# Routing in a mixture-of-experts kernel: each expert's first slot tile with its weights read in place, and the features of slot tile 0 made without a gather

## The chip, the cores and the metric

The kernel runs on one core of a Trainium2 chip. The metric is the device time of one execution in microseconds (us). The engines are TensorE (PE in the profile), VectorE (DVE), ScalarE (ACT), GpSimd (POOL) and SyncE (SP, which only issues transfers). Each engine works through its own queue in program order; the queues meet only at semaphores.

## The reference, cut to what matters

```python
x = x + cross_attention(layernorm(x), ctx)         # 32 batches x 32 queries, 257 keys, 16 heads
x = x + gated_mixing(layernorm(x))                 # neighbour mixing with a sigmoid gate
# the part that matters here: 1024 tokens, D = 128, E = 8 experts, top 2 of them, F = 512
h = layernorm(x)
logits = h @ gate_kernel                           # (1024, 8)
weights, chosen = top_k(logits, 2); weights = softmax(weights)
for each (token, choice): y = (silu(h @ w0[e]) * (h @ w1[e])) @ wo[e],  e = chosen[token, choice]
x = x + sum over the two choices of weights * y
```

## The kernel before

The attention and mixing stages take the first 140 us. The rest is the expert stage. The 2048 (token, choice) pairs are sorted by expert into slots; the slots form 23 slot tiles of 128 (`SLOT_TILES`), and each tile belongs to one expert alone. Unused slots name an empty row.

**Routing.** DVE marks each token's two experts (`pick`, and their sum `chosen`). PE turns `chosen` into counts for each expert and into ranks within the expert (L956 to L962). DVE then works out, in one chain of small instructions (L1327 to L1352), how many tiles an expert has, the first tile of it, and the tile and the place in the tile of every pair. From these it makes two sets of one-hot matrices, `in_tile` (which of 23 tiles, L1354) and `at_slot` (which of 128 places, times the row's number, L1360), sixteen of each, one for each 128 tokens and choice. DVE makes twelve of the `at_slot` matrices and ACT the last four (L701, L707). Sixteen small products on PE (L974) give `slot_row`, the table row of every slot; DVE converts it (L1365).

**Gathers.** POOL waits for `slot_row` and gathers tile after tile from the table in device memory (L560, indirect DMA). Six gathers are issued first; each later one is issued behind a scatter of an output tile (L574). The table holds, for each pair, the token's 128 normalised features, its weight and its number; SP writes it (L354) while the routing runs.

**The loop over slot tiles.** For tile s, PE transposes the gathered rows (`turn_slots`, L986), ACT copies the result to `slot_ft` (L717), PE makes the gate half and the up half (`half_hidden(s, 0)` and `half_hidden(s, 1)`, L997, four products of 128x128 each; the profile counts two instructions for an f32 product), ACT applies Silu (L739), DVE multiplies (L1425), PE projects back (`project`, L1007), and DVE weighs the output (L1408) and POOL scatters it. The queue order on PE is `half_hidden(s, 0)`, `turn_slots(s+1)`, `half_hidden(s, 1)`, `project(s-1)`. The weights of the tile's expert are first copied into `w01_now` by ACT (gate half, `gate_weights`, L725) and DVE (up half, `up_weights`, L1387), since a tile's expert is known only at run time. The last two tiles are not scattered but added by products with one-hot matrices `late_at` (L1018) to the residual, which two 512-column products (L979) put into two banks beforehand.

Of the kernel before, what the change touches and what calls it, by code (L numbers as in the profile page):

```python
# [71 lines left out]
ACT_SETS = 4  # L72
# [7 lines left out]
def build(nc, x, ctx_keys, ctx_last, weights, mix_back, vectors, rows, gate, w01, wo, out):  # L80
    with ExitStack() as stack:
# [3 lines left out]
        def sem(name):  # L85
# [75 lines left out]
        minus_row = sb("minus_row", [128, TOPK, NT])  # L161
        slot_apart = sb("slot_apart", [128, ACT_SETS, 128], F16)

        row_back = sb("row_back", [128, TOPK, NT])
        slot_nos = sb("slot_nos", [128, 128], F16)
        in_tile = sb("in_tile", [128, TOPK * NT, SLOT_TILES], F16)
        at_slot = sb("at_slot", [128, TOPK * NT, 128], F16)
# [85 lines left out]
        in_tile_ready, at_slot_ready, slot_row_done, slot_row_ready = (  # L253
            sem(n) for n in ("in_tile_ready", "at_slot_ready", "slot_row_done", "slot_row_ready"))
        slot_in_tile_ready, slot_apart_ready, act_at_slot_ready = (
            sem(n) for n in ("slot_in_tile_ready", "slot_apart_ready", "act_at_slot_ready"))
# [35 lines left out]
        logits_bank = (bank[2], bank[3], bank[4])  # L292
# [78 lines left out]
        def _(pool):  # L371
# [46 lines left out]
            def expert_constants():  # L418
# [22 lines left out]
                pool.iota(minus_row[:], [[TOK, TOPK], [128, NT]], base=-TABLE_ROWS, channel_multiplier=1,  # L441
# [121 lines left out]


# [26 lines left out]
        def _(act):  # L591
# [106 lines left out]
            act.wait_ge(consts_ready, 11)  # L698
            act.wait_ge(slot_in_tile_ready, 1)
# [3 lines left out]
            last.then_inc(slot_apart_ready, 1)  # L703
            act.wait_ge(slot_apart_ready, 1)
            for n in range(ACT_SETS):
                t = slice(NT - ACT_SETS + n, NT - ACT_SETS + n + 1)
                last = act.activation(at_slot[:, TOPK * NT - ACT_SETS + n, :], slot_apart[:, n, :], ACT.Relu,  # L707
                                      scale=minus_row[:, TOPK - 1, t], bias=row_back[:, TOPK - 1, t])
            last.then_inc(act_at_slot_ready, 1)

# [8 lines left out]
            def gate_weights(s):  # L719

                expert = act.value_load(tile_expert[0:1, s:s + 1], min_val=0, max_val=E - 1)
                if s >= 2:

                    act.wait_ge(gate_half_done, s - 1)
                act.activation(w01_now[s % 2][:, 0, :], w01_sb[:, bass.ds(expert, 1), 0, :].rearrange("p e f -> p (e f)"),  # L725
                               ACT.Copy).then_inc(gate_w_ready, 1)

            act.wait_ge(expert_in, 32 * E)
            act.wait_ge(tile_expert_ready, 1)
            gate_weights(0)  # L730
            slot_features(0)
            for s in range(SLOT_TILES):
# [7 lines left out]
                if s + 1 < SLOT_TILES:  # L740
                    gate_weights(s + 1)
# [3 lines left out]
        def _(pe):  # L745
# [206 lines left out]

            pe.wait_ge(chosen_ready, 1)
            pe.wait_ge(consts_ready, 11)
# [4 lines left out]
            pe.matmul(bank[6][:, 0:NT * E], before[:], chosen[:].rearrange("p t e -> p (t e)"),  # L959
                      start=True, stop=False, skip_group_check=True)  # L960
            for t in range(1, NT):
                last = pe.matmul(bank[6][:, t * E:NT * E], ones[:],  # L962
                                 chosen[:, 0:NT - t, :].rearrange("p t e -> p (t e)"),
                                 start=False, stop=(t == NT - 1), skip_group_check=True)
# [3 lines left out]
            pe.wait_ge(in_tile_ready, 1)  # L968
            for n in range(TOPK * NT):
                if n % NT == 0:  # L970
                    pe.wait_ge(at_slot_ready, n // NT + 1)
                elif n == TOPK * NT - ACT_SETS:
                    pe.wait_ge(act_at_slot_ready, 1)
                last = pe.matmul(bank[5][:, 0:SLOT_TILES], at_slot[:, n, :], in_tile[:, n, :],  # L974
                                 start=(n == 0), stop=(n == TOPK * NT - 1))
            last.then_inc(slot_row_done, 1)

            for n in range(2):
                pe.matmul(bank[(4, 6)[n]][:], ident[:], x2_tok[:, half_tiles(n), :].rearrange("p t d -> p (t d)"),  # L979
                          start=True, stop=False, skip_group_check=True)  # L980
# [7 lines left out]
            def half_hidden(s, m):  # L988
# [3 lines left out]
                pe.wait_ge((gate_w_ready, up_w_ready)[m], s + 1)  # L992
                if s >= 2:

                    pe.wait_ge((silu_ready, hid_ready)[m], s - 1)
                for c in range(FC):
                    last = pe.matmul(bank[2 * m + s % 2][:, tile(c)], w01_now[s % 2][:, m, tile(c)], slot_ft[s % 2][:],  # L997
# [3 lines left out]
            def project(s):  # L1001
# [4 lines left out]
                for c in range(FC):  # L1006
                    last = pe.matmul(bank[5][:, 0:D], hid_ft[s % 2][:, c, :],  # L1007
                                     wo_sb[:, bass.ds(expert[s], 1), c, :].rearrange("p e d -> p (e d)"),
# [13 lines left out]
            pe.wait_ge(tile_expert_ready, 1)  # L1022
# [7 lines left out]
            load_expert(0)  # L1030
            turn_slots(0)
            for s in range(SLOT_TILES):

                half_hidden(s, 0)
                if s + 1 < SLOT_TILES:
# [4 lines left out]
                if s >= 1:  # L1040
                    project(s - 1)
# [7 lines left out]
        def _(dve):  # L1049
# [259 lines left out]
            dve.wait_ge(consts_ready, 11)  # L1309
# [10 lines left out]
            def later(ins):  # L1320
# [6 lines left out]
            squared = later(dve.tensor_tensor(square[:], bank[7][:, 128:128 + E].unsqueeze(2).to_broadcast(ee),  # L1327
                                              tile_starts[:].unsqueeze(1).to_broadcast(ee), ALU.is_gt))
            picked = later(dve.tensor_tensor(
                pick_rank[:], pick[:],  # L1330
                bank[6][:, 0:NT * E].rearrange("p (t e) -> p t e", e=E).unsqueeze(1).to_broadcast(cte), ALU.mult))
            dve.wait_ge(dve_step, squared)
            counted = later(dve.tensor_reduce(n_tiles[:], square[:], AX.X, ALU.add))
# [10 lines left out]
            dve.wait_ge(dve_step, placed)  # L1344
            picked = later(dve.tensor_tensor(pick_rank[:], pick[:],
                                             first_tile[:].unsqueeze(1).unsqueeze(1).to_broadcast(cte), ALU.mult))
            dve.wait_ge(dve_step, ranked)
            dve.scalar_tensor_tensor(out=slot_in_tile[:], in0=rank_tile[:], scalar=-128.0, in1=rank_of[:],
                                     op0=ALU.mult, op1=ALU.add).then_inc(slot_in_tile_ready, 1)
            dve.wait_ge(dve_step, picked)  # L1350
            own(dve.tensor_reduce(first_of[:], pick_rank[:], AX.X, ALU.add))
            own(dve.tensor_tensor(slot_tile[:], first_of[:], rank_tile[:], ALU.add))  # L1352
            ne = [128, TOPK, NT, SLOT_TILES]
            dve.tensor_tensor(in_tile[:].rearrange("p (c t) s -> p c t s", c=TOPK),  # L1354
                              slot_tile[:].unsqueeze(3).to_broadcast(ne),
                              tile_no[:].unsqueeze(1).unsqueeze(1).to_broadcast(ne), ALU.is_equal).then_inc(in_tile_ready, 1)
            dve.wait_ge(slot_in_tile_ready, 1)
            for c in range(TOPK):
                for t in range(NT - ACT_SETS * c):
# [110 lines left out]
```

## Time and profile before

| what | value |
|---|---|
| median of 3 runs | 233.45 us (233.0 to 234.27) |
| the profiled execution's own time | 232.03 us |
| its span, first to last instruction | 230.0 us |
| PE busy | 207.2 us, 90% |
| DVE, ACT, POOL busy | 153.9, 143.3, 125.1 us |
| mean granted TensorE clock | 0.974 of 2.4 GHz |

The span is what the views show, from 0 to 230.0 us; 2.0 us lie around it. A share of busy time is a mean over stages with different limits, so the stage that the change touches is read by itself. Durations in the rows are in us unless they are called ns.

### The profile page before, as it was taken

How to read it: one execution, taken by the hardware profiler on the slowest of the kernel's cores; microseconds unless marked ns; L12 is line 12 of the kernel's file. 1: busy time of each engine (PE TensorE's matmuls, PEld its weight loads, DVE VectorE, ACT ScalarE, POOL GpSimd, SP SyncE). 2: the span in 40 equal slices, each digit the busy share in tenths (PEclk: the TensorE clock that was granted, in tenths of full speed). 3: DMA queues.
4: the chain of work that ended last, by engine and by line, in shares of the span. 5: the costliest groups of instructions: out<-in, count | busy, mean ns of one | idle time of the engine just before them, and what ended most of it. 6: DMA issues, size and time to landing. Idle time of an engine off the chain costs nothing.

```text
span 230.0 us, 6419 instructions
## 1 busy us (share of the span) xinstructions
PE 207.2 (90%) x2093; PEld 172.6 (75%) x2093; DVE 153.9 (67%) x516; ACT 143.3 (62%) x440; POOL 125.1 (54%) x259
## 2 busy tenths in 40 slices
PE   6789999999999999999986985289999999999980
PEld 6568778767777776877773963148999999999880
DVE  2789869778686977778678587835555566655802
ACT  2498888888889888978975455524545444444300
POOL 2665474665747564462435742073777777774313
PEclk9999999999999999999999999569999999999998
DMA  6788134060512910000000005311111111132053
GB/s 186 286 289 296 59 70 165 0 231 0 179 55 42 340 34 3 1 4 0 4 3 0 4 0 140 47 33 40 42 43 46 38 48 49 42 45 42 2 185 91
DMA packets 12817, 18.30 MB, mean 80 GB/s; under 512 B 1903, under 2 KB 8435, under 8 KB 12786
## 3 DMA queue, kind: packets, MB, share of 16 engines
q1 hardware_dynamic: 10946, 14.77, 20.2%
q0 software_dynamic: 1408, 2.58, 5.1%
q10 hardware_dynamic: 432, 0.54, 0.7%
q8 instruction: 18, 0.29, 0.5%
q14 instruction: 13, 0.11, 0.2%
HBM read 14.20 MB, written 4.01 MB: 79 GB/s over the span
## 4 chain that ended last, share of the span: by engine, by line
PE 77%; DVE 8%; DMA 6%; POOL 3%; issue 2%; ACT 2%; POOLq 1%; SPq 0%; ACTq 0%; DVEq 0%
PE bank L997 17%; PE bank L816 12%; PE bank L806 10%; PE bank L788 8%; PE bank L848 8%; PE bank L1007 8%; PE bank L790 6%; DMA pt_sb<-planes 2%; PE bank L825 2%; DMA vec_sb<-vectors 2%; PE bank L986 1%; DMA slot_sb<-table,slot_row 1%; DVE at_slot L1360 1%; DMA planes<-y_sb,y_row 1%; DVE neg_max L1150 1%
## 5 line engine op out<-in xcount | busy, mean ns | idle before, releaser
L656 ACT ACTIVATE p_sb<-bank,neg_max 128x257 f32<-128x257 f32 x128 | 59.1, 474 | 15.8 <-DVE neg_max L1150 15.8
L1150 DVE TENSOR_REDUCE neg_max<-bank 128x1 f32<-128x257 f32 x128 | 46.6, 418 | 6.4 <-PE bank L806 6.0
L997 PE MATMUL bank<-slot_ft,w_now 128*128 128x128 f32 x368 | 47.6, 276 | 0.9 <-ACT w_now L725 0.6
L997 PEld LDWEIGHTS bank<-slot_ft,w_now 128*128 128x128 f32 x368 | 44.6, 192 | 1.4 <-issue 0.7
L665 ACT ACTIVATE pt_sb<-bank 128x512 f32<-128x512 f32 x64 | 35.0, 612 | 0.6 <-PE bank L816 0.6
L501 POOL TENSOR_TENSOR o_half<-o_masked 128x64 f32<-128x64 f32 x32 | 10.2, 318 | 44.2 <-DVE o_masked L1179 44.2
L816 PE MATMUL bank<-ident,p_sb 128*128 128x128 f32 x256 | 33.2, 273 | 0.0
L560 POOL DMA_INDIRECT slot_sb<-table,slot_row x23 | 22.5, 980 | 16.7 <-DVE slot_row L1365 10.0
L574 POOL DMA_INDIRECT planes<-y_sb,y_row x21 | 24.2, 1152 | 13.6 <-DVE slot_meta L1379 7.7
L816 PEld LDWEIGHTS bank<-ident,p_sb 128*128 128x128 f32 x256 | 29.0, 141 | 0.3 <-issue 0.3
L717 ACT ACTIVATE slot_ft<-bank 128x128 f32<-128x128 f32 x23 | 6.4, 278 | 33.4 <-PE bank L986 33.4
L1425 DVE TENSOR_TENSOR hid_ft<-silu_sb,bank 128x512 f32<-128x512 f32 x23 | 15.8, 688 | 16.5 <-PE bank L997 16.5
L656 ACT ACTIVATION_READ_ACCUMULATOR p_sb<-bank,neg_max 128x1 f32 x128 | 25.9, 203 | 0.0
L806 PE MATMUL bank<-kv_sb,qbd_sb 32*128 32x257 f32 x256 | 24.0, 427 | 1.1 <-DVE kv_sb L1162 0.7
L1007 PE MATMUL bank<-wo_sb,hid_ft 128*128 x184 | 24.3, 275 | 0.0
L1007 PEld LDWEIGHTS bank<-wo_sb,hid_ft 128*128 128x128 f32 x184 | 22.4, 192 | 0.0
L788 PE MATMUL bank<-ctx_sb,w_sb 128*128 128x256 f32 x64 | 22.3, 429 | 0.0
L1162 DVE TENSOR_TENSOR kv_sb<-bank,kv_bias 128x512 f32<-128x512 f32 x32 | 21.8, 683 | 0.0
L848 PE MATMUL bank<-pt_sb,kv_sb 128*32 128x128 f32 x512 | 21.3, 279 | 0.6 <-DVE keys_part L1204 0.6
L790 PEld LDWEIGHTS bank<-w_sb,ctx_sb 128*128 128x128 f32 x128 | 19.3, 191 | 1.7
L790 PE MATMUL bank<-w_sb,ctx_sb 128*128 128x128 f32 x128 | 19.4, 274 | 0.0
L806 PEld LDWEIGHTS bank<-kv_sb,qbd_sb 32*128 32x128 f32 x256 | 11.1, 182 | 9.5 <-issue 7.2
(195 smaller groups left out, 317.9 us busy)
## 6 DMA issues: line engine op xcount, KB each, us to landing
w_sb<-w SPq DMA_DIRECT2D x8, 512.0 KB, 4.7
ctx_sb<-ctx_keys SPq DMA_DIRECT2D x7, 512.0 KB, 4.1
wo_sb<-wo SPq DMA_DIRECT2D x8, 256.0 KB, 5.1
planes<-zero_rows SPq DMA_DIRECT2D x2, 512.0 KB, 6.7
pt_sb<-planes SPq DMA_DIRECT2D x4, 256.0 KB, 4.8
table<-rows_tok SPq DMA_DIRECT2D x4, 195.0 KB
out<-norm_tok SPq DMA_DIRECT2D x2, 256.0 KB, 2.3
x_tok<-x SPq DMA_DIRECT2D x1, 448.0 KB, 4.9
```

Source lines behind the costliest of these rows:

```text
L560: pool.indirect_dma_start(slot_sb[s % SLOT_BUFS][:], None, table, bass.IndirectOffsetOnAxis(slot_row[:, s:s + 1], 0)).then_inc(slot_in[s % ...
L574: pool.indirect_dma_start(planes, bass.IndirectOffsetOnAxis(y_row[s % Y_BUFS][:], 0), y_sb[s % Y_BUFS][:], None, bounds_check=last_row, oo ...
L656: act.activation(p_sb[b % 2][:, g, :], s_bank[g][:, 0:SKV], ACT.Exp, bias=neg_max[b % 2][:, g:g + 1], accum_out=sum_last[:, 0, b, g:g + 1] ...
L665: act.activation(pt_sb[b % 2][:, t, :], pt_bank[t][:], ACT.Copy).then_inc((pt0_ready, pt1_ready)[t], 1)
L788: pe.matmul(kv_bank[:, 0:KEYS], w_sb[:, W_K], ctx[:, k, :], start=True, stop=True)
L790: last = pe.matmul(kv_bank[:, KEYS + 128 * t:KEYS + 128 * (t + 1)], ctx[:, k, tile(t)], w_sb[:, W_V], start=True, stop=True)
L806: pe.matmul(s_bank[g][:, 0:SKV], qbd_sb[b // BPT % 2][rows, b % BPT, :, :].rearrange("p j q -> p (j q)"), kv_sb[b % KV_BUFS][rows, 0, :], ...
L816: last = pe.transpose(pt_bank[t][:, tile(g)], p_sb[b % 2][:, g, tile(t)], ident[:])
L848: last = pe.matmul(o_bank[SQ * g:SQ * (g + 1), 0:128], kv_sb[b % KV_BUFS][:, 1, 128 * t + SQ * g:128 * t + SQ * (g + 1)], pt_sb[b % 2][:, ...
L997: last = pe.matmul(bank[2 * m + s % 2][:, tile(c)], w01_now[s % 2][:, m, tile(c)], slot_ft[s % 2][:], start=True, stop=True)
L1007: last = pe.matmul(bank[5][:, 0:D], hid_ft[s % 2][:, c, :], wo_sb[:, bass.ds(expert[s], 1), c, :].rearrange("p e d -> p (e d)"), start=(c ...
L1150: dve.tensor_reduce(neg_max[b % 2][:, g:g + 1], s_bank[g][:, 0:SKV], AX.X, ALU.max, negate=True).then_inc(max_ready, 1)
```

## The change

- The order of slot tiles changes: tiles 0 to 7 are the first tiles of experts 0 to 7, always, and tiles 8 to 22 take what overflows. For tiles 0 to 7 the expert is then known when the program is built, so PE reads the gate, up and output weights straight from `w01_sb` and `wo_sb`. `gate_weights` and `up_weights` run for tiles 8 to 22 alone.
- The features of slot tile 0 come without a gather. DVE makes `early_rank` (the rank of a token in expert 0, moved by -4096 for a token that chose it). POOL makes eight one-hot matrices from it, one for each 128 tokens (one `tensor_scalar` each, 128x128 f32, into `late_at[0]`). PE multiplies each with the token features and sums them up in bank 7 (`early_features`). Tile 0 is still gathered as well, for its weights and token numbers.
- The queue order on PE becomes: first residual product, counts and ranks, second residual product, `early_features(0)`, `half_hidden(0, 0)`, the sixteen `slot_row` products (`name_slots`), `half_hidden(0, 1)`, `turn_slots(1)`, and then the loop from tile 1.
- DVE's routing chain gets `early_rank`, `end_tile` (first tile plus 7 less the expert's number), `overflow`, a product with it, and a last sum with the expert's number. The row's number moves from `at_slot` to a new tile `row_in_tile`, made by one more product. DVE makes all sixteen `at_slot`, each now with one comparison; ACT's four and their helpers go.
- The ranks lie in bank 7, the last group's logits in bank 0, and the first six gathers are as before behind POOL's eight new instructions.

```diff
+            pool.wait_ge(early_rank_ready, 1)
+            for t in range(NT):
+                pool.tensor_scalar(late_at[0][:, t, :], far_slot_nos[:], early_rank[:, t, 0:1], None, ALU.is_equal
+                                   ).then_inc(early_at_ready[0], 1)
             pool.wait_ge(table_stored, 16 * (TOPK * len(GROUPS) + 1))
             pool.wait_ge(slot_row_ready, 1)
...
-            for n in range(ACT_SETS):
-                last = act.activation(slot_apart[:, n, :], slot_nos[:], ACT.Abs, scale=-1.0,
-                                      bias=slot_in_tile[:, TOPK - 1, NT - ACT_SETS + n:NT - ACT_SETS + n + 1])
...
-            gate_weights(0)
-            slot_features(0)
+            slot_features(0)
...
-                if s + 1 < SLOT_TILES:
+                if E <= s + 1 < SLOT_TILES:
                     gate_weights(s + 1)
...
+            keep_sum(0)
             pe.wait_ge(chosen_ready, 1)
...
+            keep_sum(1)
+            def early_features(s):
+                for t in range(NT):
+                    pe.wait_ge(early_at_ready[s], t + 1)
+                    last = pe.matmul(bank[7][:, 0:128], rows_tok[:, t, 0, 0:D], late_at[s][:, t, :],
+                                     start=(t == 0), stop=(t == NT - 1))
+                last.then_inc(slot_turned, 1)
+            def name_slots():
+                pe.wait_ge(row_in_tile_ready, 1)
+                for n in range(TOPK * NT):
+                    if n % NT == 0:
+                        pe.wait_ge(at_slot_ready, n // NT + 1)
+                    last = pe.matmul(bank[5][:, 0:SLOT_TILES], at_slot[:, n, :], row_in_tile[:, n, :],
+                                     start=(n == 0), stop=(n == TOPK * NT - 1))
+                last.then_inc(slot_row_done, 1)
...
-                pe.wait_ge((gate_w_ready, up_w_ready)[m], s + 1)
+                if s >= E:
+                    pe.wait_ge((gate_w_ready, up_w_ready)[m], s - E + 1)
+                weights_now = w01_sb[:, s, m, :] if s < E else w01_now[s % 2][:, m, :]
...
-            turn_slots(0)
-            for s in range(SLOT_TILES):
+            early_features(0)
+            half_hidden(0, 0)
+            name_slots()
+            half_hidden(0, 1)
+            turn_slots(1)
+            pe.wait_ge(slot_row_ready, 1)
+            for s in range(1, SLOT_TILES):
...
+            dve.scalar_tensor_tensor(out=early_rank[:], in0=chosen[:, :, 0:EARLY], scalar=-float(FAR), in1=rank[:, :, 0:EARLY],
+                                     op0=ALU.mult, op1=ALU.add).then_inc(early_rank_ready, 1)
...
+            placed = later(dve.tensor_tensor(end_tile[:], first_tile[:], seven_less[:], ALU.add))
...
+            ranked = later(dve.tensor_scalar(overflow[:], rank_tile[:], 0, None, ALU.is_gt))
...
+            own(dve.tensor_tensor(first_of[:], first_of[:], rank_tile[:], ALU.add))
+            own(dve.tensor_tensor(first_of[:], first_of[:], overflow[:], ALU.mult))
+            own(dve.tensor_tensor(slot_tile[:], first_of[:], top_at[:, :, 0:TOPK].rearrange("p t c -> p c t"), ALU.add))
...
+            dve.tensor_tensor(row_in_tile[:].rearrange("p (c t) s -> p c t s", c=TOPK),
+                              in_tile[:].rearrange("p (c t) s -> p c t s", c=TOPK),
+                              row_back[:].unsqueeze(3).to_broadcast(ne), ALU.mult).then_inc(row_in_tile_ready, 1)
...
-                for t in range(NT - ACT_SETS * c):
-                    last = dve.tensor_scalar(at_slot[:, NT * c + t, :], slot_nos[:], slot_in_tile[:, c, t:t + 1],
-                                             row_back[:, c, t:t + 1], ALU.is_equal, ALU.mult)
+                for t in range(NT):
+                    last = dve.tensor_scalar(at_slot[:, NT * c + t, :], slot_nos[:], slot_in_tile[:, c, t:t + 1], None,
+                                             ALU.is_equal)
```

## Rows read from the trace of the kernel before

**Rows 1.** The page's part 1: busy time of each engine.
```profile
PE 207.2 (90%) x2093; PEld 172.6 (75%) x2093; DVE 153.9 (67%) x516; ACT 143.3 (62%) x440; POOL 125.1 (54%) x259
```

**Rows 2.** Busy time by stretch: stretch, length, busy and (instructions) per engine, clock, DMA.
```profile
142.90:153.10 10.20, 4.90 (x31) 2.04 (x27) 6.89 (x32) 3.65 (x10) 2.49 (x3) 0.50 0.31 48
153.10:157.00 3.90, 2.96 (x23) 2.62 (x23) 1.53 (x5) 1.56 (x4) 2.99 (x4) 1.00 0.28 57
157.00:217.00 60.00, 60.00 (x539) 59.96 (x538) 36.35 (x110) 28.91 (x64) 41.20 (x39) 1.00 0.18 40
```

**Rows 3.** The chain that ended last: start, length, what, from the slot rows on.
```profile
148.50 0.40 PE bank L974 x8
...
148.92 0.19 DVE slot_row L1365
...
149.15 0.85 issue
150.00 2.78 DMA slot_sb<-table,slot_row
...
153.65 1.16 PE bank L997 x8
...
156.38 1.13 PE bank L997 x8
...
161.30 0.89 PE bank L1007 x8
...
164.09 0.89 PE bank L1007 x8
```

**Rows 4.** The timeline of the same stretch: start, length, engine, line, operation.
```profile
142.58 0.35 PE L956 MATMUL bank<-chosen,ones 128*128 128x8 bf16 x8 [1.91 <-DVE chosen L1315]
...
144.36 0.29 DVE L1345 TENSOR_TENSOR pick_rank<-pick,first_tile 128x128 f32<-128x128 f32 x1
...
145.01 0.17 DVE L1352 TENSOR_TENSOR slot_tile<-first_of,rank_tile 128x16 f32<-128x16 f32 x1
145.22 0.54 DVE L1354 TENSOR_TENSOR in_tile<-slot_tile,tile_no 128x368 f16<-128x368 f32 x1
145.68 2.76 DVE L1360 TENSOR_SCALAR at_slot<-slot_nos,slot_in_tile,row_back 128x128 f16<-128x128 f16 x12
...
148.73 3.76 PE L979 MATMUL bank<-x_tok,ident 128*128 128x512 f32 x4
...
151.55 0.96 POOL L560 DMA_INDIRECT slot_sb<-table,slot_row  x1 [0.30 <-issue]
...
154.07 0.20 DVE L1379 COPY slot_meta<-slot_sb 128x2 f32<-128x2 f32 x1 [1.05 <-DMA slot_sb<-table,slot_row]
```

**Rows 5.** Groups of instructions by form: count, busy us, mean ns of one.
```profile
L403 POOL TENSOR_SCALAR norm_tok<-x_tok,mean_var,rstd 128x128 f32<-128x128 f32 x4 | 3.2, 798 | 0.1
L470 POOL TENSOR_TENSOR x_tok<-x_tok,row_sb 128x128 f32<-128x128 f32 x8 | 3.6, 454 | 0.0
L464 POOL COPY mix_sb<-w_sb 128x128 f32<-128x128 f32 x1 | 0.3, 297 | 0.0
L1360 DVE TENSOR_SCALAR at_slot<-slot_nos,slot_in_tile,row_back 128x128 f16<-128x128 f16 x12 | 2.8, 308 | 0.0
L1080 DVE TENSOR_SCALAR rows_tok<-x_tok,mean_var,rstd 128x128 f32<-128x128 f32 x2 | 0.6, 345 | 0.0
L1133 DVE TENSOR_SCALAR kv_bias<-kv_bias,vec_sb 128x256 f32<-128x256 f32 x1 | 0.4, 356 | 3.4 <-DMA vec_sb<-vectors 3.4
L1397 DVE TENSOR_SCALAR z_ft<-token_no,late_token 128x1024 f32<-128x1024 f32 x1 | 0.8, 753 | 0.0
```

**Rows 6.** POOL beside DVE: the timeline at 120 us, and a POOL group by form.
```profile
120.27 0.69 DVE L1217 TENSOR_TENSOR scale_rows<-scales,query_ident 128x512 f32<-128x512 f32 x1
120.31 1.55 POOL L512 TENSOR_TENSOR scale_rows<-scales,query_ident 128x512 f32<-128x512 f32 x1 [1.41 <-DVE scales L1188]
...
L487 POOL TENSOR_TENSOR qbd_sb<-q_ft,head_mask 128x512 f32<-128x512 f32 x7 | 7.3, 1042 | 1.6 <-DVE q_ft L1128 1.6
```

More of the change, by code:

```diff
@@ L160, in build @@
         slot_in_tile = sb("slot_in_tile", [128, TOPK, NT])
-        minus_row = sb("minus_row", [128, TOPK, NT])
-        slot_apart = sb("slot_apart", [128, ACT_SETS, 128], F16)
+        early_rank = sb("early_rank", [128, NT, EARLY])
+        far_slot_nos = sb("far_slot_nos", [128, 128])
+        seven_less = sb("seven_less", [128, E])
+        overflow = sb("overflow", [128, TOPK, NT])
         row_back = sb("row_back", [128, TOPK, NT])
@@ L958, in _ @@
             last.then_inc(ranks_done, 1)
-            pe.matmul(bank[6][:, 0:NT * E], before[:], chosen[:].rearrange("p t e -> p (t e)"),
+            pe.matmul(ranks, before[:], chosen[:].rearrange("p t e -> p (t e)"),
                       start=True, stop=False, skip_group_check=True)
             for t in range(1, NT):
-                last = pe.matmul(bank[6][:, t * E:NT * E], ones[:],
+                last = pe.matmul(ranks[:, t * E:NT * E], ones[:],
                                  chosen[:, 0:NT - t, :].rearrange("p t e -> p (t e)"),
@@ L1006, in project @@
                 for c in range(FC):
-                    last = pe.matmul(bank[5][:, 0:D], hid_ft[s % 2][:, c, :],
-                                     wo_sb[:, bass.ds(expert[s], 1), c, :].rearrange("p e d -> p (e d)"),
+                    rows = wo_sb[:, s, c, :] if s < E else wo_sb[:, bass.ds(expert[s], 1), c, :].rearrange("p e d -> p (e d)")
+                    last = pe.matmul(bank[5][:, 0:D], hid_ft[s % 2][:, c, :], rows,
                                      start=(c == 0), stop=(c == FC - 1))
@@ L1039, in _ @@
                 half_hidden(s, 1)
-                if s >= 1:
-                    project(s - 1)
+                project(s - 1)
                 if s > STORED:
@@ L1344, in _ @@
             dve.wait_ge(dve_step, placed)
+            placed = later(dve.tensor_tensor(end_tile[:], first_tile[:], seven_less[:], ALU.add))
+            dve.wait_ge(dve_step, ranked)
+            slotted = later(dve.scalar_tensor_tensor(out=slot_in_tile[:], in0=rank_tile[:], scalar=-128.0, in1=rank_of[:],
+                                                     op0=ALU.mult, op1=ALU.add))
+            dve.wait_ge(dve_step, placed)
             picked = later(dve.tensor_tensor(pick_rank[:], pick[:],
-                                             first_tile[:].unsqueeze(1).unsqueeze(1).to_broadcast(cte), ALU.mult))
@@ L1347, in _ @@
-            dve.wait_ge(dve_step, ranked)
-            dve.scalar_tensor_tensor(out=slot_in_tile[:], in0=rank_tile[:], scalar=-128.0, in1=rank_of[:],
-                                     op0=ALU.mult, op1=ALU.add).then_inc(slot_in_tile_ready, 1)
+                                             end_tile[:].unsqueeze(1).unsqueeze(1).to_broadcast(cte), ALU.mult))
+            ranked = later(dve.tensor_scalar(overflow[:], rank_tile[:], 0, None, ALU.is_gt))
             dve.wait_ge(dve_step, picked)
             own(dve.tensor_reduce(first_of[:], pick_rank[:], AX.X, ALU.add))
-            own(dve.tensor_tensor(slot_tile[:], first_of[:], rank_tile[:], ALU.add))
+            own(dve.tensor_tensor(first_of[:], first_of[:], rank_tile[:], ALU.add))
@@ L1357, in _ @@
-            dve.wait_ge(slot_in_tile_ready, 1)
+            own(dve.tensor_tensor(in_tile[:].rearrange("p (c t) s -> p c t s", c=TOPK),
+                                  slot_tile[:].unsqueeze(3).to_broadcast(ne),
+                                  tile_no[:].unsqueeze(1).unsqueeze(1).to_broadcast(ne), ALU.is_equal))
+            dve.tensor_tensor(row_in_tile[:].rearrange("p (c t) s -> p c t s", c=TOPK),
+                              in_tile[:].rearrange("p (c t) s -> p c t s", c=TOPK),
+                              row_back[:].unsqueeze(3).to_broadcast(ne), ALU.mult).then_inc(row_in_tile_ready, 1)
@@ L1368, in _ @@
             se = [1, SLOT_TILES, E]
-            own(dve.tensor_tensor(end_tile[:], first_tile[:], n_tiles[:], ALU.add))
+            own(dve.scalar_tensor_tensor(out=end_tile[:], in0=first_tile[:], scalar=float(E), in1=n_tiles[:],
+                                         op0=ALU.add, op1=ALU.add))
             own(dve.tensor_tensor(tile_after[:], tile_no[0:1, 0:SLOT_TILES].unsqueeze(2).to_broadcast(se),
```

85 lines of the change are left out of this document (35 added, 50 removed).

## The prediction

> **What bounds the kernel now.** I read the busy times first: PE is busy 207.2 us of 230.0 [rows 1]. Then the stretches of the expert stage. From 157 to 217 us PE is busy 60.00 of 60.00 us at the full clock [rows 2]. In the chain of waits, two `project` steps of that loop lie 2.79 us apart [rows 3], so a slot tile costs 2.79 us of PE and nothing else. ACT and DVE, with their weight copies, have room there: 28.91 and 36.35 us of 60. The one gap is the routing: from 142.9 to 153.1 us PE is busy only 4.90 us of 10.20, at granted clock 0.50, the 1.2 GHz level [rows 2], and 3.76 us of that is the residual product, which waits for nothing but its turn [rows 4].
>
> The chain of waits says what sets the end of this gap: the last `at_slot` matrices, eight products to 148.90, `slot_row` to 149.11, 0.85 us until POOL issues, 2.78 us until gather 0 lands, the transposition and copy, and `half_hidden(0, 0)` at 153.65. The next one, `half_hidden(1, 0)`, starts at 156.38 [rows 3], and from there PE never waits. So everything after 156.38 is a fixed block of PE work in both kernels. The change moves the end by what it moves the start of `half_hidden(1, 0)`, plus what it changes of the clock. That tile 0 is done earlier is worth nothing by itself: tile 1 still needs a gather, and gathers still need `slot_row`.
>
> **When tile 1 can start.** Its gather is issued 1.55 us after gather 0 (150.00 and 151.55), lands at 154.07 [rows 3, 4], and a landing is followed by the first product 0.87 us later (152.78 to 153.65). From the end of `slot_row` this is 0.89 + 1.55 + 2.52 + 0.87 = 5.83 us. Before, tile 1 was not bound by it (149.11 + 5.83 = 154.94, under 156.38: it stood behind tile 0's two halves and a weight copy). So the change has slack of 1.44 us: `slot_row` may end at 150.55 without loss. Each microsecond beyond is lost.
>
> **DVE's chain.** `early_rank` adds one start-to-start step of about 0.12. `end_tile` now stands ahead of `pick_rank`, a dependent step; `slot_tile` to `in_tile` shows such a step, 0.21. `overflow` adds 0.10. The product with it and the last sum are two more dependent steps, 0.42. `row_in_tile` has the 368 elements of `in_tile`, 0.54 [rows 4]. Sum 1.39, say 1.4 us. For the `at_slot` matrices, twelve took 2.76 us at 308 ns each, so 0.223 from start to start. The new ones read one scalar instead of two. A one-scalar form costs 356 ns for 256 elements and 753 ns for 1024, which leaves 224 ns fixed; the two-scalar form of 128 f32 costs 345, of which 278 are fixed [rows 5]. So I take 54 ns off: 0.169 each, sixteen in 2.70 us, no change. The bounds are 0.223 each (+0.9 us) and 0.12 each (-0.8), the step of the smallest DVE operations. ACT's four matrices ended before DVE's, so dropping them gains nothing. With this term alone `slot_row` ends at 150.5, just inside the slack. The residual product costs nothing: half 0 fits into the 1.91 us for which PE waits for `chosen` [rows 4], and half 1 (1.9 us at 1.2 GHz) lies beside DVE's chain.
>
> **POOL's eight matrices.** `early_rank` is ready near 143.8. The trace has no one-scalar comparison on POOL. Bounds for 128x128 f32: the copy, 297 ns, and the two-scalar, two-operation `tensor_scalar`, 798 ns; the two-input `tensor_tensor` takes 454 ns [rows 5]. The row nearest in kind is the `tensor_scalar`; with half of its operations and scalars I take 0.55 us a piece, 4.4 us in all (2.4 to 6.4), from 143.9 to 148.3. Beside DVE it is more. At 120.3 us a POOL `tensor_tensor` of 512 elements took 1.55 us where the same size takes 1.04, and a DVE `tensor_tensor` with both inputs in SBUF lay beside it for 0.65 us [rows 6]; DVE wasn't slowed, POOL lost 0.51. From 144 to 150 DVE has about 2.5 us of such operations and then sixteen `tensor_scalar`. I take 1.7 us of delay, with bounds of none and 5 us (all of DVE's busy time, its reductions left out). POOL ends at 150.0.
>
> The Trainium skill, page "SBUF — State Buffer", section "Who interferes with whom", says that a DVE instruction with two SBUF inputs, or a copy or `tensor_scalar` in a two-port mode, and a GpSimd instruction exclude each other for the whole instruction. The 120.3 us pair fits it, with 0.51 us. Taken strictly it makes the two engines take turns, which is the third rival below. The page "GPSIMD Engine Reference", section "Elementwise — side-by-side cycle accounting", gives 1.03 cycles an element for bodies of one or two operations, which by an estimate at 1.2 GHz is 0.11 us beside a fixed part, a price near the copy's; the trace's 798 ns for two operations speaks against it. By it the first rival holds.
>
> **What is queued behind.** On PE `name_slots` stands behind `early_features` and `half_hidden(0, 0)`. So if POOL ends at 150.0: last product and the copy to `slot_ft` 0.7, `half_hidden(0, 0)` 1.8 (eight instructions of 0.112 us at the full clock, twice that at 1.2 GHz, which is likely since PE has little to do until then), to 152.5; sixteen small products 0.76, to 153.3; `slot_row` to 153.5. That is 2.95 us beyond 150.55, and `half_hidden(1, 0)` starts at 159.3. POOL's own gathers wait for the same thing, so nothing else delays them; SP's queue is unchanged.
>
> **The clock.** Before, the residual product filled the wait for gather 0: PE was busy from 148.73, and the clock stood at 1.00 from 153.1, in time for tile 0 [rows 2, 4]. Now that work is gone from there. PE has `half_hidden(0, 1)` (0.9 to 1.8 us) for a wait of about 5 us, so some 3.3 us of idling come just before tile 1. The trace shows that the clock was at 0.50 after 142.9, when PE had idled 1.91 us and worked little since, and that some 4.3 us of work preceded the rise. So tile 1 and perhaps 2 run partly at 1.2 GHz: a loss between 0 and 2.2 us (4.3 us at half speed); I take 1.1.
>
> Copies of weights that fall away, constants on POOL (one more of at most 0.3 us, at the start) and banks cost and gain nothing: PE is the only engine that is full after 157.
>
> **Sum.** 2.95 + 1.1 = 4.05 us. The profiled execution would go from 232.03 to 236.1 us; its own time lies 1.42 under the median, so the median goes from 233.45 to 237.5. I forecast 237.5 us, with 235.5 to 239.3 for this case alone.
>
> **Rivals.**
> - *POOL is quick* (0.35 us each, little contention: ends before 147). Then DVE alone sets `slot_row`, at 150.5, and tile 1 starts where it did. With the clock loss this gives 234.5 (chance 0.17), without it 233.4 (0.13). For it: the copy's 297 ns. Against: 798 ns and the pair at 120.3.
> - *Tile 0 delays all others heavily*: POOL and DVE take turns for most of 144 to 153, POOL ends at 152.5 or DVE's matrices do. Another 2.5 us: 240 us (0.13). For it the same pair; against it, DVE leaves gaps at each dependent step.
> - *Faster.* DVE's sixteen one-operation comparisons are much cheaper than their scalars suggest. Tile 1 then starts as soon as gather 1 allows. To gain 1.2 us, `slot_row` must end at 149.3, so the sixteen must take 1.5 us, under 0.10 each, POOL must be done by 147 and the clock must hold: 232.2 us (0.10). No DVE row of the trace is as short.
> - *Forecast*: PE's queue holds `name_slots` behind POOL's matrices and a half tile (0.47).
>
> **Range and chances.** 0.5% (1.2 us) is about what a measurement of this kernel tells from no change. From 232.8 to 240.4 I leave out the faster case and part of the heavy one. Faster by over 0.5%: 0.10. Within 0.5%: the quick case without clock loss and a part of the one with it, 0.19. Slower: 0.71.
>
> **What would show it.** In the new profile: the eight POOL instructions and their mean against 0.55 us, and their end against 150.0; `slot_row` products waiting for PE's own queue, not for DVE; `at_slot` sixteen times at 0.17 us apart; gather 0 issued near 154.4; the first product of tile 1 near 159.3; granted clock 0.50 beyond 156 us; and from the first full tile on the old 2.79 us. I am wrong if POOL is done before DVE's `at_slot`, if PE finds `at_slot` late rather than early, or if the clock is up when tile 1 starts.

## The result, and the profile after

The changed kernel takes 236.89 us in the median of 4 runs (235.7 to 237.62) against 233.22 of the kernel before (four runs, with one more than the 233.45 of the table above): a ratio of 1.0132, 95% interval 1.0095 to 1.0169. The forecast was 237.5. The profiled execution took 236.37 us with a span of 234.6, where before it was 232.03 and 230.0. Medians and ratios in this document leave out executions more than 1.5% above the same kernel's fastest: four of the ten of e8 (237.6 to 238.7 us), two of twelve of e5 (235.2), two of ten of e3 (236.1 and 236.2) and one of the kernel before in the session of e5 to e8 (235.6).

The page's line of busy times answers to [rows 1]: PE does 7.0 us more, in a span 4.6 us longer.

```profile
PE 214.2 (91%) x2108; PEld 179.0 (76%) x2108; DVE 151.0 (64%) x518; ACT 135.8 (58%) x424; POOL 127.3 (54%) x268
```

Busy time by stretch, first the three stretches of [rows 2], then finer ones (stretch, length, busy and instructions of PE, its weight loads, DVE, ACT and POOL, clock, DMA share, GB/s):

```profile
142.90:153.10 10.20, 9.36 (x63) 7.04 (x60) 7.90 (x40) 0.49 (x3) 4.96 (x8) 0.68 0.27 44
153.10:157.00 3.90, 0.66 (x4) 0.47 (x3) 0.16 (x1) 0.00 (x0) 3.15 (x3) 0.94 0.15 34
157.00:217.00 60.00, 59.15 (x500) 58.66 (x501) 29.75 (x95) 24.40 (x56) 38.65 (x39) 0.94 0.19 42
...
146.80:149.90 3.10, 2.26 (x11) 1.33 (x10) 3.07 (x16) 0.28 (x1) 2.05 (x4) 1.00 0.00 0
150.00:153.30 3.30, 3.30 (x31) 3.24 (x30) 1.54 (x8) 0.00 (x0) 0.15 (x1) 0.51 0.00 0
153.80:156.80 3.00, 0.00 (x0) 0.00 (x0) 0.00 (x0) 0.00 (x0) 2.40 (x3) 1.00 0.20 44
156.90:163.50 6.60, 5.65 (x25) 5.39 (x26) 1.59 (x5) 1.53 (x4) 2.83 (x4) 0.50 0.18 43
163.70:219.00 55.30, 55.30 (x494) 55.06 (x494) 29.94 (x97) 23.54 (x54) 36.81 (x37) 1.00 0.18 41
```

PE is filled where it used to idle, and idles where it used to work: from 153.8 to 156.8 it does nothing at all. The clock is granted in full during just those 3 us, and at half, 1.2 GHz, for the 6.6 us after them, in which tile 1 runs. From 163.7 us the old loop goes on without a gap. There was an earlier fall too, at 150.0 us, and no long wait stood ahead of that one: PE had been busy for 2.26 of the 3.10 us before it, with waits of at most 0.37 us.

The chain that ended last, in order of time, answers to [rows 3] (`z_ft` is the profile's name for the memory in which `late_at[0]` lies):

```profile
143.89 4.97 POOL z_ft L574 x8
...
148.91 0.50 PE bank L976 x2
...
149.43 0.28 ACT slot_ft L716
...
149.76 1.85 PE bank L1007 x8
151.61 0.43 PE bank L986 x16
...
152.07 0.19 DVE slot_row L1388
...
152.30 0.85 issue
153.15 1.25 POOL slot_sb L567
154.40 0.30 issue
154.70 2.56 DMA slot_sb<-table,slot_row
...
158.32 2.05 PE bank L1007 x8
...
165.80 0.89 PE bank L1018 x8
```

Read it downwards: POOL's eight comparisons, then the last of PE's feature products, tile 0's gate half (1.85 us for eight instructions, against 0.89 at the full clock), only then the `slot_row` products, and a full wait for gather 1. `project(1)` starts at 165.80, where before it started at 161.30 [rows 3]: 4.50 us of the 4.6. Of these, 1.94 had passed when tile 1 started (158.32 against 156.38) and 2.56 were lost behind it, at 1.2 GHz. The timeline of DVE in the routing answers to [rows 4]:

```profile
144.57 0.30 DVE L1358 TENSOR_SCALAR rank_tile<-rank_at 128x16 uint32<-128x16 uint32 x1
...
146.38 0.69 DVE L1374 TENSOR_TENSOR in_tile<-slot_tile,tile_no 128x368 f16<-128x368 f32 x1
...
147.11 0.59 DVE L1377 TENSOR_TENSOR row_in_tile<-in_tile,row_back 128x368 f16<-128x368 f16 x1
...
147.62 2.82 DVE L1383 TENSOR_SCALAR at_slot<-slot_nos,slot_in_tile 128x128 f16<-128x128 f16 x16
```

Sixteen one-scalar `at_slot` take 2.82 us, twelve two-scalar ones took 2.76. They end at 150.44. PE's products on them start at 151.4, so DVE was not the last: PE's own queue was, by about 1 us.

### The profile page after: what moved, and what is told of

Its sections match the earlier page's. It is cut to its first block, busy times and chain, and to the rows that moved or that the text cites. A ratio compares the mean times of both kernels' runs of the same rounds, so it can differ in the third digit from the quotient of the medians.

```text
span 234.6 us, 6316 instructions
## 1 busy us (share of the span) xinstructions
PE 214.2 (91%) x2108; PEld 179.0 (76%) x2108; DVE 151.0 (64%) x518; ACT 135.8 (58%) x424; POOL 127.3 (54%) x268
## 4 chain that ended last, share of the span: by engine, by line
PE 77%; DVE 6%; DMA 5%; POOL 5%; issue 2%; ACT 1%; SPq 1%; POOLq 1%; DVEq 0%; ACTq 0%
PE bank L1007 18%; PE bank L812 12%; PE bank L802 9%; PE bank L1018 8%; PE bank L784 8%; PE bank L844 8%; PE bank L786 6%; POOL z_ft L574 2%; DMA pt_sb<-planes 2%; PE bank L821 2%; DMA vec_sb<-vectors 1%; PE bank L994 1%; DMA slot_sb<-table,slot_row 1%; DMA planes<-y_sb,y_row 1%; DVE neg_max L1164 1%
## 5 line engine op out<-in xcount | busy, mean ns | idle before, releaser
L586 POOL DMA_INDIRECT planes<-y_sb,y_row x21 | 21.2, 1011 | 18.2 <-DVE slot_meta L1403 12.0
L1007 PE MATMUL bank<-slot_ft,w_now 128*128 128x128 f32 x240 | 30.9, 276 | 0.0
L1007 PEld LDWEIGHTS bank<-slot_ft,w_now 128*128 128x128 f32 x240 | 29.1, 192 | 0.2 <-issue 0.2
L1018 PE MATMUL bank<-wo_sb,hid_ft 128*128 (+1 forms) x184 | 25.1, 281 | 0.0
L1018 PEld LDWEIGHTS bank<-wo_sb,hid_ft 128*128 128x128 f32 x184 | 23.3, 198 | 0.0
L1007 PE MATMUL bank<-slot_ft,w_sb 128*128 128x128 f32 x128 | 20.1, 311 | 0.9 <-ACT slot_ft L716 0.9
L1007 PEld LDWEIGHTS bank<-slot_ft,w_sb 128*128 128x128 f32 x128 | 18.6, 224 | 1.4 <-issue 0.8
```

The costliest lines, as they stand in the source:

```text
L1007: last = pe.matmul(bank[2 * m + s % 2][:, tile(c)], weights_now[:, tile(c)], slot_ft[s % 2][:], start=True, stop=True)
L1018: last = pe.matmul(bank[5][:, 0:D], hid_ft[s % 2][:, c, :], rows, start=(c == 0), stop=(c == FC - 1))
```

## The experiments

Times in a trace shift by up to 2 us from run to run, since the attention stage ahead does, so the table counts from PE's first product on `chosen` (142.58 before, 142.70 after). Its times come from the profiled execution, one for each kernel; its medians and ratios from all that are counted. The ratio is to the kernel before, from the same session; in the later sessions that kernel took 233.97 (e1 to e4), 233.42 (e5 to e8) and 234.10 us (e9 to e11), so between sessions the ratios are what to compare. `project(1)` is taken from the timeline, which has it 0.17 us ahead of the chain. From there to the end of the span all traces of the table agree within 1.1 us (68.0 to 69.1 us).

| kernel | median us | ratio, 95% interval | last `at_slot` | `slot_row` | `project(1)` |
|---|---|---|---|---|---|
| before | 233.22 | | 5.86 | 6.52 | 18.55 |
| changed | 236.89 | 1.0132, 1.0095 to 1.0169 | 7.74 | 9.55 | 22.94 |
| e1 `slot_row` first | 236.21 | 1.0117, 1.0037 to 1.0197 | 7.75 | 8.39 | 21.39 |
| e2 residual in the gap | 235.27 | 1.0047, 1.0008 to 1.0086 | 7.83 | 10.15 | 20.83 |
| e8 changed, wait filled in part | 234.53 | 1.0041, 0.9993 to 1.0089 | 7.78 | 9.79 | 20.51 |
| e10 order alone | 233.49 | 0.9980, 0.9945 to 1.0015 | 7.04 | 7.70 | 18.82 |
| e11 e10 with unused comparisons | 234.93 | 1.0053, 1.0017 to 1.0089 | 7.85 | 8.51 | 21.60 |
| e7 the kernel of e11, other session | 235.84 | 1.0107, 1.0044 to 1.0169 | 7.75 | 8.41 | 19.66 |
| e4 e1, e2 and gather 1 first | 234.12 | 1.0005, 0.9966 to 1.0044 | 7.78 | 8.44 | 20.08 |
| e5 e1 and gather 1 first | 232.50 | 0.9946, 0.9912 to 0.9981 | 7.85 | 8.49 | 19.50 |
| e6 e5, comparisons on ACT | 232.50 | 0.9954, 0.9921 to 0.9986 | 7.03 | 8.28 | 19.32 |
| e9 e6, features split | 230.93 | 0.9890, 0.9834 to 0.9946 | 7.03 | 7.70 | 17.03 |

### PE's queue: `slot_row` products first (e1)

```diff
             early_features(0)
-            half_hidden(0, 0)
             name_slots()
+            half_hidden(0, 0)
             half_hidden(0, 1)
```

> One edit to the changed kernel: on PE, the sixteen slot_row products stand ahead of half_hidden(0, 0) instead of behind it. If PE's queue order makes slot_row late (my theory), slot_row ends about 1.0 us sooner: the last at_slot ends at 150.4, two sets of products take 0.5 to 0.6, so 151.2 instead of 152.3, and the idle stretch before tile 1 shrinks by up to 2.8 us, since both halves of tile 0 now fall into it. If the idle stretch drops the clock only when it is long, the clock loss of 2.6 us goes as well and the kernel gains 1 to 3.5 us against the changed one (233.4 to 236). If DVE's late at_slot alone sets slot_row (rival), the order is worth nothing: within 0.3 us of the changed kernel.

`slot_row` came 1.16 us sooner, at 8.39, right behind the last `at_slot`. So the queue order did make it late, and DVE's chain is next in line. But the median moved only from 236.89 to 236.21, less than the intervals are wide, and just outside the range given: tile 1 started 1.2 us sooner and still ran at half speed. Of its stretches the first shows the full clock up to 152.4 us, with PE busy for three quarters of it, the others PE partly idle and the clock at 0.50 before and through tile 1. Here the clock fell at 152.5, with PE at work on tile 0's gate half, ahead of the long wait for gather 1 and not behind it:

```profile
143.60:152.40 8.80, 6.60 (x56) 4.30 (x57) 7.49 (x38) 0.73 (x3) 4.96 (x8) 1.00 0.41 59
152.60:157.00 4.40, 2.13 (x10) 1.84 (x9) 0.42 (x2) 0.00 (x0) 3.15 (x4) 0.50 0.15 30
157.10:162.60 5.50, 4.96 (x22) 4.70 (x23) 1.35 (x5) 1.53 (x4) 2.73 (x3) 0.50 0.22 51
```

### The idle stretch and the clock (e2, e8)

e2 moves the residual products into the wait for gather 1:

```diff
-            keep_sum(0)
             pe.wait_ge(chosen_ready, 1)
...
-            keep_sum(1)
...
             half_hidden(0, 1)
+            keep_sum(0)
+            keep_sum(1)
             turn_slots(1)
```

> One edit to the changed kernel: both residual products move behind half_hidden(0, 1), into the wait for gather 1. slot_row is as late as in the changed kernel. If the half-speed stretch from 157 to 163 us comes from PE idling 3.5 us ahead of tile 1 (my theory), tile 1 now starts at the full clock and 2 to 2.6 us come back: 234.3 to 235. If the clock falls for another reason (rival: it was already at half at 150 to 153, so it is the thin work on PE during the whole routing stretch), tile 1 still runs at 1.2 GHz, and the products themselves, 3.8 us at that speed, may add up to 0.5 us: 236.5 to 237.5.

e8 leaves everything of the changed kernel where it is and adds work that nobody uses:

```diff
             half_hidden(0, 1)
+            for n in range(2):
+                pe.matmul(bank[1][:], ident[:], w_sb[:, 0:512], start=True, stop=True)
             turn_slots(1)
```

> The changed kernel with one addition: behind half_hidden(0, 1), in the wait for gather 1, PE makes two 512-column f32 products into a bank that is free, whose results nobody reads. slot_row stays at 9.6 us after chosen and tile 1 can start at 15.6. If idling ahead of tile 1 costs the clock (my theory), most of the 2.6 us lost behind tile 1's start come back: 234.3 to 235.3. If the fall has nothing to do with the idling (rival), nothing changes: 236.5 to 237.

Both agree with the first theory in kind. e2 took 235.27 us, 0.3 above its range, with `slot_row` 0.6 us later than expected. e8, at 234.53, is inside its range. Both ratios (1.0047 and 1.0041) lie below the changed kernel's 1.0132, with intervals that just don't touch. In e8 `slot_row` is nearly as late as in the changed kernel (9.79), tile 1 starts as late (15.75 against 15.62), and yet `project(1)` comes 2.43 us sooner. PE did more work and was done earlier. The windows of e8, up to tile 1 and through it; in the second the clock is full:

```profile
156.00:158.90 2.90, 0.96 (x3) 0.12 (x1) 0.00 (x0) 0.00 (x0) 2.00 (x3) 1.00 0.19 46
159.90:163.70 3.80, 3.80 (x34) 3.80 (x35) 2.08 (x8) 1.11 (x3) 1.89 (x2) 1.00 0.23 53
```

So what PE does ahead of tile 1 bears on the clock that tile 1 gets. How long PE may idle is not shown. The two products filled 1.88 us of the wait, and PE of e8 then idled 2.08 us and kept the full clock; e5, below, idles 2.09 us and loses it. Nor is it shown that filling always helps: the trace is of one of the six executions that the median is taken from, and the other four have no trace and took as long as the changed kernel's longest (237.62) or longer.

### The tile order alone, and POOL beside DVE (e3, e7, e10, e11)

e3 and e10 are one kernel in two sessions: the new tile order with weights in place, tile 0 gathered, no `early_rank`, the residual products behind the `slot_row` products as before. e7 and e11 are the same with `early_rank` and POOL's comparisons made and not used. The main lines of e3's edit, against the changed kernel:

```diff
-            pool.wait_ge(early_rank_ready, 1)
-            for t in range(NT):
-                pool.tensor_scalar(late_at[0][:, t, :], far_slot_nos[:], early_rank[:, t, 0:1], None, ALU.is_equal
-                                   ).then_inc(early_at_ready[0], 1)
...
-            keep_sum(0)
...
-            keep_sum(1)
...
-            early_features(0)
-            half_hidden(0, 0)
             name_slots()
-            half_hidden(0, 1)
-            turn_slots(1)
+            keep_sum(0)
+            keep_sum(1)
+            turn_slots(0)
             pe.wait_ge(slot_row_ready, 1)
-            for s in range(1, SLOT_TILES):
+            for s in range(SLOT_TILES):
...
-            dve.scalar_tensor_tensor(out=early_rank[:], in0=chosen[:, :, 0:EARLY], scalar=-float(FAR), in1=rank[:, :, 0:EARLY],
-                                     op0=ALU.mult, op1=ALU.add).then_inc(early_rank_ready, 1)
```

> One part alone: the new order of slot tiles with weights in place for tiles 0 to 7, but tile 0 is gathered as before, POOL makes no comparisons, and the residual products stand behind the slot_row products, as before. It shows DVE's chain without POOL beside it. By my sum DVE's additions cost 1.4 us: first at_slot at 147.0 instead of 145.7, slot_row at 150.5; tile 0 starts at 155.0 with the clock up, tile 1 about 2.1 us later with no copy of weights to wait for: 157.2 against 156.4, so 234.0 us, 0.8 over before. If POOL's comparisons didn't slow DVE (rival), the first at_slot starts where the changed kernel has it, at 147.6, and the small operations of the chain keep their 0.29 to 0.31 us.

> As the kernel with the tile order alone (tile 0 gathered), but POOL makes its eight comparisons all the same and nobody uses them for a product. It has the price of POOL beside DVE by itself. If they hold each other up, slot_row ends 0.6 to 0.7 us later than without (7.7 us after chosen becomes 8.4) and the kernel is 0.3 to 0.9 us slower than that one; if not (rival), both agree within 0.2 us, early_rank's 0.1 included.

The first session gave 233.44 us for e3 (ratio 0.9987, 0.9941 to 1.0032; the expectation below has 2.0 us to e7, from e3's median over all ten), the second 235.84 for e7 (1.0107, 1.0044 to 1.0169). The 2.4 us between them were more than expected, so both ran once more side by side. e3's first `at_slot` is at 4.36 and `slot_row` at 7.71, so DVE's chain is as forecast and its rival is out.

> The kernel with the tile order alone, once more, beside the one with unused comparisons on the same chip: their first difference, 2.0 us in the medians of two sessions, is more than the 0.7 us by which slot_row moved. If only the late slot_row costs, this one is 0.5 to 1.0 us faster than its partner; if the comparisons cost more in another place, 1.5 to 2.5 us.

> The kernel with the tile order alone and eight unused comparisons on POOL, once more. slot_row at 8.4 us after the first product on chosen. Slower than its partner by 0.5 to 1.0 us if the late slot_row is all, by 1.5 to 2.5 us if there is more.

The difference is now 1.44 us (233.49 and 234.93), between the two expectations. At `slot_row` it is 0.81 us (7.70 and 8.51). In the two profiles `project(1)` is 2.78 us apart, the rest of it behind `slot_row`, where the clock came up later in e11. The trace of e7, which is the same program as e11, says that the comparisons need not bring this: there the clock is up before tile 0, and `project(1)` is 0.84 us behind e10's, little more than `slot_row` (0.71). In both PE had just made its residual products at 1.2 GHz. The stretch of these products and one of tile 0 and 1, first in e7, then in e11:

```profile
152.20:155.30 3.10, 3.10 (x4) 0.98 (x4) 1.09 (x5) 0.00 (x0) 1.70 (x2) 0.50 0.02 4
157.00:160.00 3.00, 3.00 (x27) 3.00 (x28) 0.93 (x3) 0.77 (x2) 2.08 (x4) 1.00 0.20 44
...
151.20:154.70 3.50, 3.50 (x4) 0.91 (x4) 1.03 (x5) 0.00 (x0) 2.18 (x2) 0.50 0.07 19
156.00:159.60 3.60, 3.60 (x17) 3.60 (x18) 0.21 (x1) 0.77 (x2) 2.71 (x3) 0.50 0.22 56
```

So two executions of one program differ here by 1.94 us at `project(1)`, and a single pair of traces can't price the clock. Whether the comparisons make the late rise more frequent stays open. What POOL does to DVE is plain. DVE without comparisons (e10):

```profile
145.98 0.17 DVE L1352 TENSOR_TENSOR end_tile<-first_tile,seven_less 128x8 f32<-128x8 f32 x1
...
147.04 0.17 DVE L1363 TENSOR_TENSOR first_of<-first_of,overflow 128x16 f32<-128x16 f32 x1
...
147.47 0.54 DVE L1366 TENSOR_TENSOR in_tile<-slot_tile,tile_no 128x368 f16<-128x368 f32 x1
148.04 0.54 DVE L1369 TENSOR_TENSOR row_in_tile<-in_tile,row_back 128x368 f16<-128x368 f16 x1
```

DVE with them (e11), without the first and with two more, which took 0.17 and 0.16 in e10:

```profile
144.47 0.28 DVE L1352 CAST rank_at<-rank_of 128x16 uint32<-128x16 f32 x1
...
144.78 0.30 DVE L1356 TENSOR_SCALAR rank_tile<-rank_at 128x16 uint32<-128x16 uint32 x1
...
146.07 0.27 DVE L1369 TENSOR_TENSOR first_of<-first_of,overflow 128x16 f32<-128x16 f32 x1
...
146.60 0.69 DVE L1372 TENSOR_TENSOR in_tile<-slot_tile,tile_no 128x368 f16<-128x368 f32 x1
147.32 0.59 DVE L1375 TENSOR_TENSOR row_in_tile<-in_tile,row_back 128x368 f16<-128x368 f16 x1
```

The comparisons run back to back through all of this. Some operations take 0.05 to 0.15 us longer beside them, others nothing; which ones, and why, is not shown. Over the chain this is 0.67 us at the first `at_slot` (4.35 and 5.02), 0.1 of it `early_rank`.

### Three edits, two, and a version that beats both (e4, e5, e6, e9)

```diff
-            for s in range(SLOT_BUFS):
+            for s in (1, 2, 0, 3, 4, 5):
                 gather(s)
```

> Changed kernel with three edits: slot_row products ahead of tile 0's halves, both residual products in the wait for gather 1, and POOL gathers tiles 1 and 2 ahead of tile 0, whose rows are needed only for its weights. By my theory slot_row ends at 151.2, gather 1 is the first one and lands 3.7 us later, tile 1 starts at 155.8 with the clock up, 0.6 ahead of the kernel before: 232.6 to 233.4 us. If the clock falls anyway, 235 to 236; if DVE sets it all and the clock stays up, the gain over the changed kernel is that of the gather order and the residual products alone, 3.5 us or more.

This edit is the third; the other two are those of e1 and e2. e4 gave 234.12 us, the same as before, a miss by 0.7 us. Its gather of tile 1 was in time, but PE was still at its own residual products: with them in the gap (3.05 us, most of it at 1.2 GHz) tile 1 started at 15.3 instead of 13. Filling a gap helps only up to its length. e5 leaves the residual products where the change had put them:

> Changed kernel with two edits: slot_row products ahead of tile 0's halves, and POOL gathers tiles 1 and 2 ahead of tile 0. The residual products stay in the routing, where they are hidden. Times below count from the first product on chosen. slot_row should end at 8.4 us, as with the first edit alone; gather 1 is now the first and lands 3.7 us later, at 12.1, and tile 1 starts at 13.0, against 13.8 in the kernel before and 15.6 in the changed one. Tile 0's halves (3.6 us at 1.2 GHz) fill the wait for the gather whole, so there is no idling ahead of tile 1. My theory (late gather plus idle clock make up the loss): 232.5 to 233.6 us, at or under before. Rival (the clock is low because of the thin work on PE through the routing, whatever fills the wait): tile 1 runs at half speed for some 3 us, 234.5 to 235.5.

232.50 us, ratio 0.9946. e5 differs from e1 by the order of the gathers alone, and the ratio falls from 1.0117 to 0.9946, intervals apart: this is the edit that wins the time back. Tile 1 started at 13.1, as worked out. What was wrong is that no idling would be left: tile 0's halves ran at the full clock, 2.0 us in place of 3.6, and PE idled 2.09 us. The half clock came back at 156.2 in the profiled execution, just behind tile 1's start, for about 3.4 us, so `project(1)` is at 19.50.

```profile
153.20:155.00 1.80, 0.00 (x0) 0.00 (x0) 0.00 (x0) 0.00 (x0) 1.25 (x2) 1.00 0.16 37
156.20:159.50 3.30, 3.30 (x18) 3.30 (x18) 1.02 (x4) 0.87 (x3) 2.58 (x3) 0.52 0.25 61
```

e6 takes the comparisons off POOL, with ACT idle there anyway. POOL's eight go, a constant of ones (`one_each`) comes, and ACT gets:

```diff
+            for t in range(NT):
+                last = act.activation(late_at[0][:, t, :], far_slot_nos[:], ACT.Abs, scale=-1.0, bias=early_rank[:, t, 0:1])
+            last.then_inc(apart_ready, 1)
+            act.wait_ge(apart_ready, 1)
+            for t in range(NT):
+                act.activation(late_at[0][:, t, :], late_at[0][:, t, :], ACT.Relu, scale=-1.0, bias=one_each[:, 0:1]
+                               ).then_inc(early_at_ready[0], 1)
```

> As the gather-1-first kernel, but the eight one-hot matrices of tile 0 are made by ACT (absolute difference, then 1 minus it cut at zero: sixteen ACT instructions) instead of by POOL. If POOL's comparisons slow DVE (0.17 us operations took 0.28 to 0.30 beside them), DVE's small operations return to 0.17, the two of 368 elements from 0.69 and 0.59 to 0.54, and slot_row ends at 7.8 instead of 8.4 us after chosen: 0.6 us faster than the kernel with POOL, 232 to 233 us. Rival: the longer operations belong to the operands and not to POOL; slot_row stays at 8.4 and the two kernels are equal. If ACT takes longer than 6 us for its sixteen, the slot_row products wait behind it and it is slower.

DVE's part came true: the last `at_slot` at 7.03 instead of 7.85. `slot_row` gained only 0.21, since ACT's sixteen instructions (4.9 us) end at 6.1 and PE's feature products behind them, at half speed, at 7.7. The median is that of e5, 232.50. So e9 splits the features:

```diff
                 for t in range(NT):
+                    if t == 6:
+                        name_slots()
                     pe.wait_ge(early_at_ready[s], t + 1)
...
             early_features(0)
-            name_slots()
             half_hidden(0, 0)
```

> As the kernel in which ACT makes the comparisons, but on PE the slot_row products stand behind six of tile 0's eight feature products instead of behind all eight. DVE's last at_slot is at 7.0 us after the first product on chosen, and slot_row should follow at 7.7 to 7.8 instead of 8.3. If the position in PE's queue was what held slot_row there, tile 1 starts up to 0.5 us sooner, where PE runs at the full clock, and the median falls by 0.3 to 0.5 us against that kernel, to 232.1. If tile 0's own halves at 1.2 GHz stand in front of tile 1 by then (rival), nothing changes in the time.

230.93 us, ratio 0.9890: 1.1% faster than the kernel before, more than expected. `slot_row` is at 7.70, tile 1 starts at 12.27, at the full clock. The chain of e9:

```profile
148.01 2.68 PE bank L987 x12
...
150.90 0.41 PE bank L997 x8
...
151.33 0.19 DVE slot_row L1398
...
152.41 2.76 DMA slot_sb<-table,slot_row
...
156.08 1.13 PE bank L1018 x8
```

PE idled only 0.7 us ahead of gather 1 here, and the clock held. Its 6 runs lie between 230.32 and 233.0. That e9 beats the kernel before is clear; that it beats e6 is not quite, since the two intervals overlap (0.9946 and 0.9921), and part of the 1.57 us between their medians may be clock and session and not order.

## Why the prediction was right

**What bounds the kernel, and the formula.** Right. All that counts is when tile 1 starts and the clock it finds: 1.94 and 2.56 us make up 4.50 of the 4.6 us. The path from `slot_row` to tile 1 was put at 5.83 us and measured 6.06 (152.26 to 158.32); the transfer took 0.04 us more, the rest lies in short steps between landing and first product. The slack of 1.44 us is real: `slot_row` came 3.15 us later than before (152.26 against 149.11) and tile 1 only 1.94, so 1.21 us were hidden, the slack less the 0.23 of the longer path.

**DVE's chain.** 1.4 us were forecast, 0.12 of it for `early_rank`. Without that and without POOL beside it (e10) the first `at_slot` is 1.25 us later (4.35 against 3.10), with both 1.82. Sixteen one-scalar matrices cost what twelve two-scalar ones did, as worked out from the fixed parts [rows 5].

**POOL.** 0.55 us a piece was the estimate; they took 0.636 at a mean, 4.97 us for eight, with DVE beside them throughout. The contention was mis-sized and given to the wrong engine. I had read from the pair at 120.3 us [rows 6] that POOL waits and DVE doesn't, and added 1.7 us to POOL. POOL ended at 148.86, not at 150.0, and DVE was the one to wait, by some 0.5 to 0.6 us. Whether POOL waited too is not shown, since no run has its comparisons without DVE beside them. The rule of the Trainium skill, page "SBUF — State Buffer", section "Who interferes with whom", says that either engine may be the one that waits; e10 and e11 agree, with 0.17 against 0.27 and 0.54 against 0.69 us. Its strict form, which shuts the other engine out for the whole instruction, the runs do not show: no DVE operation took over 0.15 us longer beside comparisons of 0.6 us. So the rival in which the two engines take turns throughout did not come: 4.97 us of POOL work cost DVE 0.6.

**What is queued behind.** Right in kind: `slot_row` stood behind `early_features` and `half_hidden(0, 0)`, the latter at half speed (1.85 us against 1.8). Forecast 153.5, measured 152.26; 1.1 of the 1.2 us between are POOL's. e1 shows that the order was worth 1.16 us at `slot_row`, though the time of the whole kernel doesn't tell it from nothing.

**The clock.** That work missing ahead of tile 1 would cost clock was right, the size wrong in the other direction: 1.1 us taken, 2.56 measured, over my upper bound of 2.2. I had bounded the loss by the 4.3 us of work that preceded the rise before. In the changed kernel the clock stayed at half for 6.8 us. e8, with nothing else changed, shows that the missing work is behind it: with the wait filled in part, 2.43 of the 2.56 come back. That idling just ahead of tile 1 is what drops the clock, as the prediction has it, is shown only in part: in e1 the clock fell before the wait, e5 and e8 idled alike and ended differently, and the one program of e7 and e11 had either level. The two misses, 1.0 us too much for `slot_row` and 1.5 too little for the clock, nearly cancelled in the profiled executions (4.05 forecast, 4.5 found) and left a median 0.6 us under the forecast. That it came so close is luck.

**The signs.** Of those that the prediction named, most came: `at_slot` 0.17 us apart, PE's own queue last, the clock at 0.50 beyond 156 us, the old 2.79 us from the first full tile on. Gather 0 was issued at 153.15 for 154.4, tile 1 started at 158.32 for 159.3. One sign of being wrong came as well: POOL was done (148.86) before DVE's `at_slot` (150.44). The queue on PE still made the difference, but by 1 us and not by more, and with it gone DVE's chain, not POOL, sets `slot_row` (e1).

**The rivals.** POOL was not quick, and the heavy case did not come. The faster one asked for cheaper `at_slot`; they were not. What did make a faster kernel was none of my rivals: gathering tile 1 first (e5), and on top of it the comparisons off the engine that holds up DVE, with `slot_row` behind no other work (e9). Of these only the gather order shows clearly by itself.

## What to carry to other kernels

Before making the first piece of a loop early, find what the second piece waits for; if that is the same chain, what is added to the chain, or queued ahead of its last step on any engine, is lost once the slack is used up (here 1.44 us). Work that seems to wait idly in a queue, as the residual products did, may be holding the clock up for what follows; when it moves, see what then fills the wait (e2 and e8 gave back about 2 us). When tile 0 needs no gather, gather tile 1 first. And price a clock loss by many executions: two traces of one program lay 1.94 us apart.

## What the runs showed of the hardware

- The scatter of one and the same program goes in large part with the clock. Of 25 executions of the kernel before in one session, the 11 with a mean clock of 0.957 to 0.959 took 234.3 to 235.0 us and the 12 with 0.972 to 0.975 took 231.9 to 234.1. With ten to twelve runs the intervals here are still 0.8 to 0.9 us to either side.
- The granted clock was full while PE idled from 153.8 to 156.8 and fell just as tile 1 came. It can also fall while PE works: at 150.0 in the changed kernel, and at 152.5 in e1 with PE busy for 6.60 of the 8.80 us before.
- POOL's `tensor_scalar` with one scalar and one operation takes 0.593 to 0.701 us for 128x128 f32, against 0.798 with two of each: most of it does not depend on the second operation. On ACT the same matrices take two instructions each, 0.31 us from start to start of an instruction.
